# Splitting expert inputs before the scatter, and placing row-maximum products ahead of the scores

## The edit

The normalised rows are given their scale and bias on VectorE, then split into high part (VectorE) and remainder (GpSimd) before they are scattered. A scattered row holds both parts, 1 KB in place of 512 bytes. A tile is transposed in four pieces, not two, and one ScalarE copy moves both parts to where the products read them; the split of each tile is gone. The buffer of fetched expert outputs has one copy, not two, and the scatters stand further apart in the order. In each half step the products for the row maxima stand in front of the scores. At a group's end the value product of its last step stands behind the first scores of the next group, and the copy of the sum and its transposes one step later.

```diff
@@ when_front
-            out.append((at + (BURST + (1 - BURST) * i / (2 * TT)) / 4 + 0.0001, ("max", n, t, i // 2, 1 - i % 2)))
+            out.append((at + (BURST + (1 - BURST) * i / (2 * TT)) / 4 - 0.0001, ("max", n, t, i // 2, 1 - i % 2)))
@@ when_attention
-            if kt:
+            if step:
                 out.append((here + (1 - BURST) / TT / 8 + 0.005, ("pv", n, step - 1)))
-            elif t:
-                out += [(at + 0.02, ("pv", n, step - 1)), (here + 0.005, ("keep", n, t - 1)),
-                        (here + 0.035, ("turn_out", n, t - 1))]
+            if kt == 1 and t:
+                out += [(here + 0.005, ("keep", n, t - 1)), (here + 0.035, ("turn_out", n, t - 1))]
@@ when_routing
-             ("g_pick", 0.215), ("g_weigh", 0.245))
+             ("g_split", 0.205), ("g_pick", 0.22), ("g_weigh", 0.245))
@@ when_experts
-    out += [(b + 1.305 + 0.0115 * i, ("scatter", m, i)) for i in range(4 * TT)]
+    out += [(b + 1.305 + 0.0175 * i, ("scatter", m, i)) for i in range(4 * TT)]
...
-        out.append((at - 0.05 + 0.03 * odd, ("x_split", m, s)))
@@ tensor_program x_turn
-                for h in range(HALVES):
-                    last = pe.transpose(dst[:, P * h:P * (h + 1)], xg[:, tile % 2, h, :], ident[:])
+                for part in range(2):
+                    for h in range(HALVES):
+                        at = TILE * part + P * h
+                        last = pe.transpose(dst[:, at:at + P], xg[:, tile % 2, h, part, :], ident[:])
@@ tensor_program hidden
-                    pe.wait_ge(x_lo, tile + 1)
+                    pe.wait_ge(act_freed, act_ring.count("x_turn", m, s))
...
-                    pe.matmul(cols, hi, t_hi[:, tile % 2, :], start=True, stop=False)
-                    pe.matmul(cols, hi, t_lo[:, tile % 2, :], start=False, stop=False)
-                    last = pe.matmul(cols, lo, t_hi[:, tile % 2, :], start=False, stop=True)
+                    pe.matmul(cols, hi, t_parts[:, tile % 2, 0, :], start=True, stop=False)
+                    pe.matmul(cols, hi, t_parts[:, tile % 2, 1, :], start=False, stop=False)
+                    last = pe.matmul(cols, lo, t_parts[:, tile % 2, 0, :], start=False, stop=True)
@@ scalar_program x_turn
-                if tile >= 2:
-                    act.wait_ge(x_lo, tile - 1)
-                act.activation(tT_s[:, tile % 2, :], src, ACT.Identity,
-                               bias=ln_wb[:, 3:4], scale=ln_wb[:, 2:3]).then_inc(act_freed, 1)
+                act.copy(t_parts[:, tile % 2, :, :].rearrange("p a t -> p (a t)"),
+                         filled("x_turn", m, s)[:]).then_inc(act_freed, 1)
@@ vector_program g_normal, g_split, x_split
-                normal(tn[:, r % 2], z[:, r % 2], m_mv, m_small[:, 2, :]).then_inc(g_normed, 1)
+                for t in range(TT):
+                    last = dve.scalar_tensor_tensor(tn[:, t, :], z[:, r % 2, t, :], m_mv[:, t, 0:1], ln2_w[:],
+                                                    ALU.subtract, ALU.mult)
+                link(last)
+                for t in range(TT):
+                    last = dve.scalar_tensor_tensor(tn[:, t, :], tn[:, t, :], m_small[:, 2, t:t + 1], ln2_b[:],
+                                                    ALU.mult, ALU.add)
+                last.then_inc(g_normed, 1)
+
+            def g_split(r):
+                if r >= 2:
+                    dve.wait_ge(xs_done, 16 * 4 * TT * (r // 2))
+                dve.wait_ge(g_normed, r + 1)
+                dve.tensor_copy(parts[:, r % 2, :, 0, :], tn[:]).then_inc(g_hi, 1)
...
-                dve.tensor_copy(t_hi[:, tile % 2, :], tT_s[:, tile % 2, :]).then_inc(x_hi, 1)
@@ pool_program g_split, scatter, x_split, y_get
+            def g_split(r):
+                pool.wait_ge(g_hi, r + 1)
+                pool.tensor_tensor(parts[:, r % 2, :, 1, :], tn[:], parts[:, r % 2, :, 0, :].bitcast(F32),
+                                   ALU.subtract).then_inc(g_lo, 1)
...
-                                        tn[:, j // TT, j % TT, :], None).then_inc(xs_done, 16)
+                                        parts[:, j // TT, j % TT].rearrange("p a c -> p (a c)").bitcast(F32),
+                                        None).then_inc(xs_done, 16)
...
-                pool.tensor_tensor(t_lo[:, tile % 2, :], tT_s[:, tile % 2, :], t_hi[:, tile % 2, :].bitcast(F32),
-                                   ALU.subtract).then_inc(x_lo, 1)
...
-                    if r >= 2:
-                        pool.wait_ge(combined, r - 1)
+                    if r:
+                        pool.wait_ge(combined, r)
```

More of the change, by code:

```diff
@@ L211, in when_experts @@
             out += [(at - 0.25, ("w_load", m, s)), (at - 0.16, ("x_load", m, s)), (at - 0.09, ("x_turn", m, s)),
-                    (at - 0.085, ("x_split", m, s)), (at, ("hid", m, s, 0)), (at + 0.02, ("hid", m, s, 1)),
+                    (at, ("hid", m, s, 0)), (at + 0.02, ("hid", m, s, 1)),
                     (at + 0.13, ("out", m, s, 0)), (at + 0.14, ("out", m, s, 1)), (at + 0.145, ("y_store", m, s))]
@@ L277, in build @@
         w_o = sb("w_o", [P, P])
-        ln_wb = sb("ln_wb", [P, 4])
+        ln_wb = sb("ln_wb", [P, 2])
         w_gate = sb("w_gate", [P, NE])
@@ L345, in build @@
         hid = sb("hid", [P, 2, HC, TILE])
-        tn = sb("tn", [P, 2, TT, C])
+        tn = sb("tn", [P, TT, C])
+        parts = sb("parts", [P, 2, TT, 2, C], F32R)
+        ln2_w = sb("ln2_w", [P, C])
+        ln2_b = sb("ln2_b", [P, C])
         tT = q_f[:]
@@ L375, in build @@
         w_rows = sb("w_rows", [P, W_SLOTS, WROW], F32R)
[L376 to L379, removed]
+        xg = sb("xg", [P, 2, HALVES, 2, C])
+        t_parts = sb("t_parts", [P, 2, 2, TILE], F32R)
         y_sb = sb("y_sb", [P, 2, HALVES * C])
-        y_g = sb("y_g", [P, 2, 2, TT, C])
+        y_g = sb("y_g", [P, 2, TT, C])
         all_w = nc.dram_tensor("all_w", (NE * P, WROW), F32).ap()
-        xs = [nc.dram_tensor(f"xs{i}", (ROWS, C), F32).ap() for i in range(2)]
+        xs = [nc.dram_tensor(f"xs{i}", (ROWS, 2 * C), F32).ap() for i in range(2)]
         ys = [nc.dram_tensor(f"ys{i}", (ROWS, C), F32).ap() for i in range(2)]
@@ L428, in build @@
         xg_in = [sem(f"xg_in{i}") for i in range(2)]
-        x_hi, x_lo = sem("x_hi"), sem("x_lo")
+        g_hi, g_lo = sem("g_hi"), sem("g_lo")
         y_kept = sem("y_kept")
         y_out = [sem(f"y_out{i}") for i in range(2)]
-        y_in, combined = [sem(f"y_in{i}") for i in range(2)], sem("combined")
+        y_in, combined = sem("y_in"), sem("combined")
         def retentions(n):
@@ L476, in _ @@
                 load(w_o[:], a["L0_ffn_w_o"])
-                for i, n in enumerate(("ln1_w", "ln1_b", "ln2_w", "ln2_b")):
+                for i, n in enumerate(("ln1_w", "ln1_b")):
                     load(ln_wb[:, i:i + 1], a["L0_ffn_" + n].rearrange("(p o) -> p o", o=1))
+                load(ln2_w[:], a["L0_ffn_ln2_w"].partition_broadcast(P))
+                load(ln2_b[:], a["L0_ffn_ln2_b"].partition_broadcast(P))
                 load(w_gate[:], a["L0_ffn_w_gate"])
@@ L750, in g_turn @@
                 pe.wait_ge(g_normed, r + 1)
-                transposes(for_act("g_turn", r), tn[:, r % 2]).then_inc(act_filled, 1)
+                transposes(for_act("g_turn", r), tn).then_inc(act_filled, 1)
             def g_logits(r):
@@ L883, in g_turn @@
             def g_turn(r):
-                act.activation(tT, filled("g_turn", r)[:], ACT.Identity,
-                               bias=ln_wb[:, 3:4], scale=ln_wb[:, 2:3]).then_inc(act_freed, 1)
+                act.copy(tT, filled("g_turn", r)[:]).then_inc(act_freed, 1)
             def g_pick(r):
@@ L892, in x_turn @@
                 tile = TILES * m + s
-                src = filled("x_turn", m, s)[:, 0:TILE]
-                if tile >= 2:
-                    act.wait_ge(x_lo, tile - 1)
-                act.activation(tT_s[:, tile % 2, :], src, ACT.Identity,
-                               bias=ln_wb[:, 3:4], scale=ln_wb[:, 2:3]).then_inc(act_freed, 1)
+                act.copy(t_parts[:, tile % 2, :, :].rearrange("p a t -> p (a t)"),
+                         filled("x_turn", m, s)[:]).then_inc(act_freed, 1)
             def hidden(m, s, half):
@@ L1175, in turn_out @@
             def turn_out(n, t):
+                if NG * n + t:
+                    before = NG * n + t - 1
+                    dve.wait_ge(dve_freed, dve_ring.count("turn_out", before // NG, before % NG))
                 src = filled("turn_out", n, t)[:, 0:T].rearrange("p (q g r) -> p q g r", q=TT, g=G)
@@ L1194, in g_normal @@
             def g_normal(r):
+                if r:
+                    dve.wait_ge(g_lo, r)
+                dve.wait_ge(g_root, r + 1)
+                for t in range(TT):
[7 more added lines that the diff above has]
+            def g_split(r):
                 if r >= 2:
                     dve.wait_ge(xs_done, 16 * 4 * TT * (r // 2))
-                dve.wait_ge(g_root, r + 1)
```

(44 more changed lines are left out.)

## The program it belongs to

```python
h = x + attention(layer_norm(x, ln1_w, ln1_b), ...)   # 16 heads of 8 channels
t = layer_norm(h, ln2_w, ln2_b).reshape(B * T, D)
probs = softmax(t @ w_gate); tw, ti = top_k(probs, 2); tw = tw / sum(tw)
for e in range(8):                                    # hidden width 512
    we = sum(where(ti == e, tw, 0))
    out += we[:, None] * (gelu(t @ w1[e] + b1[e]) @ w2[e] + b2[e])
return h + out
```

## The kernel as it stood

| | before |
|---|---|
| median of 3 runs | 4234.1 us (4221.93 to 4238.85) |
| profiled execution | 4231.93 us, span 4230.0 us |
| TensorE products, busy | 3548.1 us, 84% |
| VectorE busy | 2629.6 us, 62% |
| ScalarE busy | 2569.8 us, 61% |
| GpSimd busy | 1719.1 us, 41% |
| granted TensorE clock, mean | 0.89 of full speed |
| DMA | 330.34 MB, 78 GB/s |

### Its profile

One profiled execution on the slowest core, in us unless ns is written; L12 is line 12 of the kernel. 1 busy time (PEld: TensorE's weight loads), 2 busy tenths in 40 slices (PEclk: granted clock), 3 DMA queues, 4 the chain that ended last, 5 costly groups with the idle time before them and its releaser, 6 DMA issues.

```text
span 4230.0 us, 66480 instructions
## 1 busy us (share of the span) xinstructions
PE 3548.1 (84%) x24880; PEld 2248.4 (53%) x24880; DVE 2629.6 (62%) x5650; ACT 2569.8 (61%) x4979; POOL 1719.1 (41%) x2148
## 2 busy tenths in 40 slices
PE   4888998888878889898998989898898888888865
PEld 2444565545545455565555656555565545455545
DVE  4666656666766666756667676656766767676521
ACT  1444666666657566665766666666666666666743
POOL 1112225253453534435353343524435353544445
PEclk8778999989889899898999989999898888888877
DMA  5000222222222222222222222222222222222335
GB/s 166 1 1 21 71 75 80 74 74 78 68 79 77 82 81 76 80 74 78 87 78 87 65 85 78 83 84 67 86 67 86 76 83 77 74 84 72 104 109 156
DMA packets 213796, 330.34 MB, mean 78 GB/s; under 512 B 23912, under 2 KB 170472, under 8 KB 213352
## 3 DMA queue, kind: packets, MB, share of 16 engines
q0 software_dynamic: 50944, 238.57, 17.2%
q1 hardware_dynamic: 162536, 87.53, 7.2%
HBM read 265.46 MB, written 63.19 MB: 78 GB/s over the span
## 4 chain that ended last, share of the span: by engine, by line
PE 62%; DVE 18%; ACT 8%; issue 6%; POOL 4%; DMA 1%; POOLq 0%; DVEq 0%; SPq 0%; ACTq 0%
PE bank L729 12%; PE bank L798 9%; PE bank L717 9%; DVE neg_max L1171 7%; PE bank L786 4%; PE bank L575 3%; PE bank L788 3%; PE bank L787 3%; ACT L873 2%; ACT probs L873 2%; PE bank L576 2%; PE bank L545 2%; PE two L697 2%; DVE tn L949 2%; PE two L641 1%
## 5 line engine op out<-in xcount | busy, mean ns | idle before, releaser
L1171 DVE TENSOR_REDUCE neg_max<-two 128x2 fp32r<-128x1024 f32 x1024 | 1249.0, 1223 | 942.2 <-PE two L697 933.7
L873 ACT ACTIVATE probs<-bank 128x512 f32<-128x512 f32 x2048 | 1112.8, 600 | 334.2 <-PE bank L717 328.8
L717 PE MATMUL bank<-Qs,Km 32*128 32x512 f32 x2048 | 659.0, 540 | 73.9 <-ACT probs L873 50.5
L798 PE MATMUL bank<-w_rows,hid 128*128 128x128 f32 x3840 | 618.2, 312 | 62.9 <-ACT probs L873 30.6
L798 PEld LDWEIGHTS bank<-w_rows,hid 128*128 128x128 f32 x3840 | 551.3, 219 | 175.9 <-ACT probs L873 69.7
L697 PE MATMUL two<-Km,Qs 32*128 32x512 f32 x2048 | 565.1, 546 | 75.0 <-DVE neg_max L1171 72.2
L729 PE MATMUL bank<-probs,val 128*32 128x512 f32 x4096 | 616.6, 677 | 0.0
L905 ACT ACTIVATE hid<-bank,w_rows 128x256 f32<-128x256 f32 x960 | 389.5, 475 | 243.0 <-PE bank L788 239.4
L1401 POOL TENSOR_TENSOR t_lo<-tT_s,t_hi 128x256 fp32r<-128x256 f32 x240 | 193.8, 807 | 804.3 <-DVE t_hi L1267 803.8
L717 PEld LDWEIGHTS bank<-Qs,Km 32*128 32x128 f32 x2048 | 257.1, 198 | 404.6 <-ACT probs L873 210.2
L786 PE MATMUL bank<-t_hi,w_rows 128*128 128x256 f32 x960 | 308.2, 321 | 145.6 <-issue 145.1
(11 more groups left out here) (260 smaller groups left out, 5815.2 us busy)
## 6 DMA issues: line engine op xcount, KB each, us to landing
xg<-xs SPq DMA_DIRECT2D x240, 128.0 KB
ys<-y_sb SPq DMA_DIRECT2D x240, 128.0 KB, 1.8
x<-in_x SPq DMA_DIRECT2D x16, 256.0 KB, 3.2
xs<-tn,row_of POOLq DMA_INDIRECT x256, 2.2
y_g<-ys,row_of POOLq DMA_INDIRECT x256, 2.5
out<-x SPq DMA_DIRECT2D x16, 256.0 KB, 2.5
xs<-x SPq DMA_DIRECT2D x4, 960.0 KB, 14.2
w_rows<-all_w,w_row_of POOLq DMA_INDIRECT x240, 5.2
```

What stands on the lines that cost most here:

```text
L717: pe.matmul(for_act("s", n, step, g)[:], Km[rows, t % 2, P * kt:P * (kt + 1)], Qs[rows, t % 2, :], start=True, stop=True).then_inc(act_fil ...
L798: last = pe.matmul(dst[:, 0:P], hid[:, tile % 2, c, P * h:P * (h + 1)], w2, start=(c == 0), stop=(c == HC - 1))
L873: act.activation(probs[:, step % 2, g, :], filled("s", n, step, g)[:], ACT.Exp, scale=SCALE).then_inc(act_freed, 1)
L1171: dve.tensor_reduce(neg_max[:, t % 2, qt, cols], filled("max", n, t, qt, half)[:].rearrange("p (g k) -> p g k", g=2), AX_X, ALU.max, negat ...
```

## Timing with the edit

The edit saved 4.9% of the run time.

The changed kernel takes 4027.36 us (median of 4 runs, 4023.36 to 4031.27) against 4236.07 us before. The ratio is 0.9514, with a 95% interval of 0.949 to 0.9537. The profiled execution has a span of 4021.5 us and a mean granted clock of 0.924 (before: 4230.0 us and 0.890).

A forecast was written before the change was run, and what follows sets the result against it. The prediction took TensorE to bound the kernel, with 62% of the chain that ended last. Its terms +65, -100, -20, -30 and +15 summed to -70 us, so 4165 us, range 4060 to 4280.

The forecast's parts named there:

- The moved group boundary: Last value product behind the next scores: frees the group boundary, but its successor waits for a later copy of the sum, +15 us.
- The maxima ahead of the scores: Half steps: with maxima in front, VectorE gets them earlier more often than ScalarE gets scores later, -30 us.
- The split's wait: Before the first expert product: most of TensorE's 145.6 us put down to the split, the rest to weight rows, -100 us.
- The added transposes: Tile transposes: 480 become 960, about 100 us more, a third swallowed by existing waits on ScalarE, +65 us.
- ScalarE's copy of both halves: ScalarE, behind the tile transposes: its work was forecast to stay as it was, with no term in the sum.
- VectorE lighter by 50 us: VectorE loses the split's copies, gains one copy per image and a costlier normalisation: some 50 us lighter, counted as -20 us.
- The prediction's way to slower: Before the first expert product: the 145.6 us are weight rows and remain, all added transposes paid, 4290 us; slower 0.28.

## Afterwards

### Why the prediction was wrong

**The main cause of the gain is TensorE's clock, which the prediction left out.** It forecast 4165 us (4060 to 4280), and the kernel took 4027.36 us; the direction was right, the size was not. It summed products and waits at one fixed speed, which puts a change of clock at nothing. But of the 208.5 us between the two profiled spans, 157.3 are TensorE's busy time (3548.1 to 3390.8 us, with 480 transposes more) and 51.2 its time outside products; time at half clock fell from 931 to 611 us, and TensorE's busy time within it from 790.6 to 469.8 us. Half of that difference, an estimated 160 us at most, is the size of the whole fall in busy time. That the clock brings the gain and does not only follow it is shown by added work: the split without the two order changes took 4185.86 us at a granted clock of 0.884; with four unneeded products more behind a group's first scores it took 4116.78 us at 0.923, and with the same products in mid-group 4273.11 us at 0.890.

The sum went wrong in its order terms. Its terms for the split (transposes +65, wait -100, VectorE -20) make -55 us, and the split without the two order changes measured -45.5 us (4231.4 to 4185.86), in part by luck, as the single terms below show. Its terms for the two orders (-30 and +15) make -15 us, and putting both orders on the split measured -158.5 us (4185.86 to 4027.36).

**The moved group boundary: +15 us forecast, wrong in sign; this is the step that failed.** The prediction saw the last value product of a group moved behind the next group's first scores, and a successor that waits for a later copy. Measured: putting the boundary back cost 56 us in the changed kernel (4083.43 us), and with the maxima behind the scores the boundary is worth 119 us (4185.86 to 4067.2 us). Putting the value product alone back cost 62 us, so its place is what matters. It did not shorten waits: between the kernels of 4185.86 and 4067.2 us the time outside products rose from 596.7 to 648.8 us, while busy time fell from 3583.9 to 3409.7 us. What it did was to keep the clock up. At a boundary ScalarE's gelu and exponentials hold TensorE (waits of 0.43 and 0.69 us at one boundary of the split without the order changes). In the kernel before, the clock fell 37 times, over 128 groups, between 4.5 and 7 us behind a group's first scores; with the value product standing at about 3.8 us it fell there once, with the value product alone put back 39 times, and with unneeded products standing at about 4 us in the split without the order changes 3 times (40 without them). Half-clock time in the first 16 us behind a group's first scores fell from 602 to 296 us; in the rest of the span it went from 327 to 319 us.

**The maxima ahead of the scores: -30 us forecast, 40 measured** in the changed kernel (4067.2 us with them behind). The reason given, that VectorE gets its products earlier, is borne out: its idle time in front of the maxima is 733.6 us with them behind and 643.9 us with them ahead. The larger effect is again the clock: without the boundary's move the maxima's place brought 102 us (4185.86 to 4083.43 us) and busy time fell by 108.3 us, from 3583.9 to 3475.6. On the split, the boundary's move alone brings the clock from 0.884 to 0.922 and the maxima's place alone to 0.901, and together they bring less than their sum. How the maxima's place does it was not isolated.

**The split's wait: -100 us forecast; right in cause.** The 145.6 us in front of the first expert product were nearly all the split, not the weight rows: they fell to 3.8 us, of which 3.1 are weight rows. A version of the kernel before that only starts each tile's read, transpose and split about 8 us earlier, all work kept, cut them to 26.3 us and took 4068.11 us, 3.99% less. Time outside products fell by 93.2 us there and by 85.2 us with the split ahead of the scatter alone. But that split alone gained only 1.02%, because its busy time rose by 35.8 us, with the added transposes in it.

**The added transposes: +100 us, a third of it hidden behind waits, so +65, forecast; 54.6 us measured** in the changed kernel (102.1 to 156.7 us) and 59.5 us with the split alone. The size is near, the reason is not the one given: TensorE's busy time for a tile's transposes went from 0.43 us for two to 0.65 us for four, so the added ones were cheaper, and no run shows a third of them hidden in waits on ScalarE. ScalarE's copy of both halves, 141.5 us, costs about what the activation it replaces did (135.9 us), as forecast.

**VectorE lighter by 50 us: wrong.** Normalisation, copy and split together fell only from 169.9 us (93.2 for the normalisation, 76.7 for the copies) to 147.1 us (97.3 + 36.5 + 13.3), and its whole busy time rose from 2629.6 to 2651.4 us. So the -20 us put down for it had no ground; its own arithmetic, 18% of 50 us, gives -9. The prediction's way to slower does not add up either: all transposes paid and no wait removed make 4234.1 + 100 - 20 - 30 + 15 = 4299 us by its own terms, not 4290, and both lie above its range.

The Trainium skill, in "TensorE: Matmul & The Clock Gate" under "What's actually happening", says that "the default state is throttled, and activity releases the throttle". The run with extra products at the boundary agrees: more activity in one place, clock 0.884 to 0.923. With the same products in mid-group it was 0.890, so more activity as such was not enough here.

### What to carry to other kernels

When TensorE bounds a kernel (here it is busy 84% of the span) and its mean granted clock is below 1 (here 0.89), price an order change by where the clock falls, not by waits alone: look for the place after which the same products take much longer (here eight output products took 1.92 us and 1.16 us), and see what work can be moved ahead of it. One such place shows only the price; count the falls over all repetitions to see what a move does. A few unneeded products put there are a cheap test of whether the clock is at stake. And a wait for a chain of three engines can often be removed by starting the chain earlier in the order: here that gave 3.99% for three changed lines of the order, against 4.86% for the whole change. The early start together with the two order changes was not run.

### What the runs showed of the hardware that was not expected

Adding work made the kernel faster: with the split but without the two order changes, four unneeded products at the end of each of 128 groups, 162.1 us of busy time, and 69 us less in all. And waits as short as 0.43 and 0.69 us, close together, were followed by a stretch at half clock (0.50 from 2010 to 2014 us, with 1.12 us without products in the four us before), while in the changed kernel there are places with as much idle time that stayed at 1.00, as these two stretches show (stretch, its length, busy time of PE, PEld, DVE, ACT and POOL with counts, granted clock, DMA share, GB/s).

```profile
2620.00:2624.00 4.00, 3.38 (x28) 1.71 (x24) 3.93 (x10) 3.10 (x7) 1.37 (x2) 1.00 0.00 0
2624.00:2628.00 4.00, 2.70 (x20) 2.12 (x21) 3.84 (x9) 1.08 (x2) 0.32 (x1) 1.00 0.75 246
```

Idle time alone does not tell where the clock falls. What kind of product keeps it up best, and why the place of the maxima matters to it, stay open.
